# Block 1 of a graph network: score tiles left of the diagonal by transposing kept copies

### What does this kernel compute?

```python
h = relu(layernorm(x))                         # input of layer 1
h = einsum('bnc,cd->bnd', h, W) + b_lin
scores = einsum('bnd,bmd->bnm', h, h) * graph[None]   # h with itself: symmetric before the mask
scores = where(scores == 0.0, -1e16, scores)
attention = softmax(scores, axis=2)
x = x + einsum('bnm,bmd->bnd', attention, h) + b
```

### What does the change do?

Of the scores of unit u only the tiles on and right of the diagonal are multiplied. ScalarE copies the tiles right of the diagonal from PSUM to a new SBUF buffer (`upper`), ahead of the in-place sum, and later units get the tiles left of the diagonal as transposes of these copies. In the table the power step pw0 moves to the first half of unit 1 and ot0 from unit 2 to the first half of unit 3. The wait of the first unit's scores is now tied to the step hT1.

```diff
--- before.py
+++ after.py
@@ -29,7 +29,7 @@
 
 
 
-AUX1 = {1: ([], ["pw0"]), 2: ([], ["ot0"]), 3: ([], ["pw1"]), 4: (["h0T0"], ["h0T1"]), 5: (["hT0"], ["hT1"]),
+AUX1 = {1: (["pw0"], []), 3: (["ot0"], ["pw1"]), 4: (["h0T0"], ["h0T1"]), 5: (["hT0"], ["hT1"]),
         6: (["hrow0"], ["norm"]), 7: (["ot1"], ["hrow1"])}
 LN_AT = (0, 1)
 SCALE_AT = 2
@@ -506,6 +506,7 @@
         hrow = sb("hrow", [P, 2, T, D], F32)
         z = sb("z", [P, 2, N], BF16)
         prob = sb("prob", [P, 2, N], F32)
+        upper = sb("upper", [P, P * T * (T - 1) // 2], F32)
         top = sb("top1", [P, T], F32)
         nmax = sb("nmax", [P, T], F32)
         den = sb("den", [P, 2, T], F32)
@@ -551,6 +552,7 @@
         aux_ready = sem("aux_ready")
         aux_free = sem("aux_free")
         s_ready = sem("s_ready")
+        upper_kept = sem("upper_kept")
         z_done = sem("z_done")
         zfar_done = sem("zfar_done")
         top_done = sem("top_done")
@@ -579,6 +581,7 @@
         scores = [banks[:, 2 * k:2 * k + 2, :].rearrange("p a n -> p (a n)") for k in range(2)]
 
         PER = 11
+        right_of = [P * (i * (T - 1) - i * (i - 1) // 2) for i in range(T)]
         PW = 2
         SYM_POOL = 3
         VSTEPS = 5 * PW + 1
@@ -832,6 +835,12 @@
                 nc.scalar.activation(prob[:, u % 2, :], scores[u % 2], ACT.Exp, bias=nmax[:, u:u + 1],
                                      accum_out=den[:, par, u:u + 1]).then_inc(exp_done, 1)
 
+            def keep_upper(U, u):
+
+                act.wait_ge(z_done, U + 1)
+                nc.scalar.activation(upper[:, right_of[u]:right_of[u] + P * (T - 1 - u)], scores[u % 2][:, P * (u + 1):N],
+                                     ACT.Copy).then_inc(upper_kept, 1)
+
             def evac_hi(ub, u):
                 U = ub * T + u
                 act.wait_ge(thi_ready, U + 1)
@@ -865,6 +874,8 @@
                 for u in range(T):
                     if bk != 0 or u >= 1:
                         exp_unit(U0 + u - 1, (u - 1) % T, par if u >= 1 else 1 - par)
+                    if u < T - 1:
+                        keep_upper(U0 + u, u)
                     for s in pieces[u][0]:
                         aside(s)
                     if bk != 0 or u >= 2:
@@ -944,6 +955,8 @@
             def max_unit(U, u):
 
                 hold(zfar_done, U + 1)
+                if u < T - 1:
+                    dve.wait_ge(upper_kept, U // T * (T - 1) + u + 1)
                 nc.vector.tensor_tensor_reduce(scores[u % 2], scores[u % 2], z[:, u % 2, :], 1.0, -3.0e38, ALU.add, ALU.max,
                                                top[:, u:u + 1]).then_inc(top_done, 1)
                 if not isinstance(U, int) or U >= T:
@@ -1135,9 +1148,15 @@
                 else:
 
                     pe.wait_ge(adjT_copied, 2 * U + 2)
-                for k in range(2):
-                    ins = nc.tensor.matmul(scores[u % 2][:, HALF * k:HALF * (k + 1)], hT[:, par, P * u:P * (u + 1)],
-                                           hT[:, par, HALF * k:HALF * (k + 1)], start=True, stop=True)
+                if u > 0:
+                    pe.wait_ge(upper_kept, U // T * (T - 1) + u)
+                for i in range(u):
+                    c = right_of[i] + P * (u - i - 1)
+                    nc.tensor.transpose(scores[u % 2][:, P * i:P * (i + 1)], upper[:, c:c + P], ident[:, :])
+                for lo, hi in ((P * u, HALF), (max(HALF, P * u), N)):
+                    if lo < hi:
+                        ins = nc.tensor.matmul(scores[u % 2][:, lo:hi], hT[:, par, P * u:P * (u + 1)], hT[:, par, lo:hi],
+                                               start=True, stop=True)
                 ins.then_inc(s_ready, 1)
 
             def transpose_unit(U, u):
@@ -1208,7 +1227,7 @@
                 for u in range(T):
                     if u == 0:
 
-                        pe.wait_ge(aux_free, base(bt) - (2 if bk == 0 else 3))
+                        pe.wait_ge(aux_free, 4 if bt == 0 else base(bt - 1) + lists(0 if bt == 1 else None)[1].index("hT1") + 1)
                     scores_unit(U0 + u, u, par)
                     aside(0, u)
                     if bk != 0 or u >= 2:
```

### Where does the old version spend its time?

How to read it: one execution, slowest core, us unless ns; L and a number is a source line. 1 busy time by engine, 2 the same in 40 slices (tenths; PEclk the granted TensorE clock), 3 DMA queues, 4 the chain that set the end, 5 groups by cost and what they waited for, 6 DMA issues and landing times.

```text
span 1243.4 us, 25633 instructions
## 1 busy us (share of the span) xinstructions
PE 1137.4 (91%) x10166; PEld 754.3 (61%) x10166; DVE 813.4 (65%) x1709; ACT 789.8 (64%) x1436; POOL 535.7 (43%) x835
## 2 busy tenths in 40 slices
PE   5699999999997689999999999999999999997685
PEld 3355665566665366576676576677667667654454
DVE  4876777677674347766756765675685676675374
ACT  3355554555441377867877877887795796877462
POOL 3433333333441124255555556547437627534401
PEclk9799999999999699999999999999999999999797
DMA  7001011101100200201200300400400210120100
GB/s 211 1 18 35 1 35 34 35 1 36 34 18 1 76 2 19 60 2 35 77 2 20 93 1 2 111 2 2 111 2 2 77 36 2 45 68 1 34 1 17
DMA packets 64213, 42.26 MB, mean 34 GB/s; under 512 B 2272, under 2 KB 61024, under 8 KB 64096
## 3 DMA queue, kind: packets, MB, share of 16 engines
q1 hardware_dynamic: 64096, 40.64, 11.7%
HBM read 21.76 MB, written 12.58 MB: 28 GB/s over the span
## 4 chain that ended last, share of the span: by engine, by line
PE 49%; ACT 9%; POOL 3%; DVE 3%; issue 1%; DMA 1%; SPq 0%; ACTq 0%; DVEq 0%; POOLq 0%
PE banks L1944 14%; PE banks L1933 9%; PE banks L1960 8%; PE banks L444 6%; ACT prob L1595 4%; PE banks L436 2%; PE banks L472 2%; PE banks L1917 2%; DVE prob L1744 1%; PE banks L429 1%; ACT pt L1605 1%; PE banks L1909 1%; ACT pt L1616 1%; PE banks L1901 1%; POOL post L293 1%
## 5 line engine op out<-in xcount | busy, mean ns | idle before, releaser
L1744 DVE CUSTOM_DVE_ANT_0 prob<-banks,off 128x1024 f32<-128x1024 f32 x256 | 306.8, 1219 | 134.0 <-PE banks L1933 133.6
L1595 ACT ACTIVATE prob<-prob,ntop 128x1024 f32<-128x1024 f32 x256 | 295.4, 1154 | 19.4 <-DVE ntop L1744 18.5
L1944 PEld LDWEIGHTS banks<-ident,prob 128*128 128x128 f32 x2048 | 227.6, 142 | 118.8 <-issue 63.0
L1944 PE MATMUL banks<-ident,prob 128*128 128x128 f32 x2048 | 276.2, 278 | 16.3 <-ACT pt L1605 13.3
L1933 PE MATMUL banks<-qk 32*128 32x512 f32 x512 | 147.7, 653 | 11.5 <-DMA kswap<-qk 6.4
L1933 PE MATMUL banks<-kswap,qswap 32*128 32x512 f32 x512 | 147.7, 653 | 0.0
L1605 ACT ACTIVATE pt<-banks 128x512 f32<-128x512 f32 x148 | 88.4, 597 | 92.9 <-PE banks L1944 92.4
L757 POOL TENSOR_SCALAR z<-z 128x1024 bf16<-128x1024 bf16 x64 | 67.1, 1048 | 153.2 <-DVE z L941 152.9
L1139 PE MATMUL banks<-hT 128*128 128x512 f32 x256 | 126.3, 617 | 5.2 <-ACT prob L832 3.7
L1616 ACT ACTIVATE pt<-banks 128x512 f32<-128x512 f32 x192 | 115.2, 600 | 24.6 <-PE banks L1944 24.6
L832 ACT ACTIVATE prob<-banks,nmax 128x1024 f32<-128x1024 f32 x64 | 71.2, 1113 | 90.0 <-DVE nmax L953 89.6
(11 more groups left out here) (201 smaller groups left out, 1772.9 us busy)
## 6 DMA issues: line engine op xcount, KB each, us to landing
xin<-in_x SPq DMA_DIRECT2D x8, 512.0 KB, 5.1
pt<-in_adj SPq DMA_DIRECT2D x8, 512.0 KB, 10.3
after_block<-xn SPq DMA_DIRECT2D x8, 512.0 KB, 3.5
h1x<-after_block SPq DMA_DIRECT2D x8, 512.0 KB, 4.5
x_of_two_batches<-h1x SPq DMA_DIRECT2D x8, 512.0 KB, 3.2
qswap<-qk SPq DMA_DIRECT2D x16, 256.0 KB, 3.8
hid<-x_of_two_batches SPq DMA_DIRECT2D x7, 512.0 KB, 5.4
hid<-after_block SPq DMA_DIRECT2D x7, 512.0 KB, 4.0
```

The source lines that it names most:

```text
L1595: nc.scalar.activation(prob[:, u % SLOTS, :], prob[:, u % SLOTS, :], ACT.Exp, bias=ntop[:, u:u + 1], scale=-1.0, accum_out=den[:, par, u:u ...
L1744: nc.vector.tensor_tensor_reduce(prob[:, u % SLOTS, :], scores[u % 2], off[:, u // H, :], 1.0, 3.0e38, ALU.add, ALU.min, ntop[:, u:u + 1]) ...
L1944: ins = nc.tensor.transpose(banks[:, BANK_T + half, P * q:P * (q + 1)], prob[:, u % SLOTS, P * t:P * (t + 1)], ident[:, :])
```

### How long did it take before?

| | |
|---|---|
| median of 3 runs | 1243.63 us (1242.17 to 1244.23) |
| the profiled execution | 1245.2 us, span 1243.4 us, granted clock 0.97 |
| TensorE (PE) busy | 1137.4 us, 91% of the span |
| VectorE (DVE) | 813.4 us, 65% |
| ScalarE (ACT) | 789.8 us, 64% |
| GpSimd (POOL) | 535.7 us, 43% |

### What was expected?

The prediction took TensorE to set the pace in block 1: 2.7 us saved a batch, 21 us over eight, less 2 to 4 us for waits and the last batch, giving 1225 us, range 1217 to 1238 us.

### What happened to the run time?

Change in run time: -1.3%.

The kernel takes 1225.7 us (1225.3 to 1229.38) against 1243.04 us for the kernel before in the same measurement: ratio of the means 0.9867, 95% interval 0.9845 to 0.9888, faster by about 17 us.

A forecast was written before the change was run, and what follows sets the result against it.

The forecast's parts named there:

- TensorE's time comes off the end: Block 1, 80 to 320 us: TensorE busy 80.00 of 80 us, so its saved time shortens the kernel unless new waits arise.
- 2.7 us a batch: TensorE scores: 28 of 64 tiles become transposes, saving 28 x 0.106 = 3.0 us a batch, less 0.3 us.
- the 0.3 us: Two products only 128 columns wide: 190 ns weight loads exceed 0.107 us of columns, perhaps giving back 0.3 us a batch.
- The price is the distance of starts, not a record's duration: TensorE tiles priced from starts of gapless instruction groups: 0.215 us multiplied, 0.109 us transposed.
- ScalarE has room for the copies: ScalarE, busy about 42 of 80 us: seven added copies, 3584 columns, take about 4.2 us a batch, which it has free.
- The copy of row 0: Tightest copy: mask 1.22 us and copy about 1.0 us, against 0.87 + 1.72 us of TensorE work before it is wanted.
- The moved helper steps cost nothing by themselves: Helper steps moved in the table fill units in TensorE's order and cost nothing by themselves.
- The rival to the forecast: ScalarE's mask wait delays TensorE half a microsecond in 56 copying units: 28 us against 21 saved, near 1251 us; slower: 0.10.
- Over eight batches: Block 1: the saving of 2.7 us a batch counted in all eight batches, 21 us.
- The 4 of 80 us: Last batch: TensorE already idles for 4 of 80 us, covered by the 2 to 4 us allowance.
- 21 us less 2 to 4 us: Whole kernel: 21 us saved over eight batches, less 2 to 4 us in all for waits and the last batch.

### Why was the prediction right, and where its steps missed?

The main cause: in the six steady batches TensorE is busy without a gap at a granted clock of 1.00, and 28 of 64 score tiles of a batch now cost it about half. A batch fell from 42.44 to 39.56 us; with these tiles multiplied again, and all else of the change kept, it took 42.39 us and the kernel 1246.85 us beside 1244.42 us for the kernel before.

- **TensorE's time comes off the end: right.** It was and stayed busy for 80.00 of 80 us in the steady stretches.
- **2.7 us a batch: right in kind, a little low.** The sum took a multiplied f32 tile at 0.215 us and a transposed one at 0.109 us from starts, less 0.3 us for the weight loads of two products only 128 columns wide. Measured were 2.87 us. The mis-sized term is the 0.3 us: no time shows for these loads. In unit 3 a wide product follows, and 640 columns take 209.71 - 208.63 = 1.08 us, 1.075 us at 0.215 us a tile; in unit 7 of the last batch the narrow product takes 351.48 - 351.26 = 0.22 us. In unit 7 of a steady batch 0.36 us pass (230.07 - 229.71), but there the next group, the output's transposes, waits for VectorE to release its bank; the profile puts 0.16 us before their weight load on that. The Trainium skill, page "FP8 and Floating Point Precision", section "TensorE Precision Notes", says that a true FP32 product is four passes through the array. The trace agrees: 512 columns take 0.86 us, 4.0 cycles a column at the granted 2.4 GHz. A transposed f32 tile takes 0.109 us, 2.0 cycles a column.
- **The price is the distance of starts, not a record's duration: right.** A transpose's record lasts 273 ns, and a batch's 28 of them would have seemed to cost 7.6 us; their starts are 0.11 us apart. The Trainium skill, page "TensorE: Matmul & The Clock Gate", section "Part 4: PE-mode transpose", gives about 275 ns for a 128 x 128 bf16 transpose in a kernel's context. The f32 records here have that length, but pipelined they cost less than half of it.
- **ScalarE has room for the copies: right.** Seven copies of 0.92 down to 0.28 us take 4.2 us a batch, as forecast, and cost no time in a steady batch. The copy of row 0, named as the tightest of them, ended at 198.13 us, 0.2 us before TensorE took it.
- **"The moved helper steps cost nothing by themselves": right as a cost, but it missed what they are worth.** With the moves and the copies and all tiles multiplied, a steady batch took 42.39 us against 42.44 us before, so the moves cost nothing there. In the change they are what keeps TensorE free of waits: with the power step, the output's transposes and the first unit's wait put back as they were, the change took 1235.33 us, ratio 0.9925 to before where the whole change has 0.9867. In that run the output step came ahead of a mask on VectorE and pushed mask, copy and normalization back by about its 1.1 us, and the step that transposes the normalized rows waited for them in each steady batch, 7.1 us in six. The rival to the forecast, that ScalarE makes TensorE wait behind the mask (put at half a microsecond in 56 units, 28 us), was thus real in one unit of a batch, and the table had to be moved to keep it out.
- **"Over eight batches": wrong step.** The saving was counted in batch 0 as well, where TensorE was busy for only 34.87 of 45.91 us. There the copies tie unit 1 to the first mask (a wait of 8.79 us), and the batch took 1.63 us longer instead of 2.9 us less. Without the copies in batch 0 alone it took 45.40 us instead of 47.54 us; how much of this is a lower granted clock (0.79 with the copies, 0.85 without) is not separated. The last batch gave 1.82 us instead of 2.87; a wait of TensorE for GpSimd's parts of the convolution grew from 0.21 to 1.55 us there. The 4 of 80 us that the forecast took for idle time of the last batch lie mostly behind it: in the batch itself TensorE was busy for 43.98 of 44.88 us.
- **Why the number fits so well.** The forecast was 21 us less 2 to 4 us; in the trace the batches give 17.24 + 1.82 - 1.63 = 17.4 us, and the medians 17.3 us. The losses at both ends were larger than allowed for, the steady batches gave more, and the misses nearly cancel: that it fits within a microsecond is luck.

What stays open: the profiled execution of the change is 3.7 us longer than the median of its runs, and one trace can't say which stretch that is. Its first scores start at 27.79 us, those of the other four traces at 26.34 to 27.17 us, so some of it seems to lie ahead of block 1.

### What carries over to other kernels?

Where an engine is busy without a gap at full clock, its own time is worth its full price, and a half-price way to the same data on the same engine pays if the helper work lies on an engine with room. Multiply such a saving only by the repetitions in which that engine is the limit; the first and last ones often wait for something else. When a new step is put into an in-order engine, look at each queue behind it: with helper steps left in their old places, one of them 1.1 us long on VectorE, more than a third of this gain was gone.

### What did the runs show of the hardware beyond what was expected?

A 128-column f32 product costs about its width, though it comes as two records whose weight loads last 190 ns each, and half of 0.215 us is only 0.107 us: 0.22 us of 1.08 us in unit 3, where a wider one with the same weights follows, and 0.22 us in unit 7 of the last batch, where transposes follow. The trace has the two loads of unit 7 in a steady batch within 0.30 us, not 0.38, so they overlap.

The four f32 records after a power step took 1.80 us before, not 1.72 us, as the start of the next group shows in the timeline of the kernel before:

```profile
333.65 1.96 PE L1139 MATMUL banks<-hT 128*128 128x512 f32 x4
335.45 1.04 PE L1150 MATMUL banks<-ident,prob 128*128 128x128 f32 x8
```

Three of eight units had this before (two power steps and the norm step), so they had some 0.08 us more each to give. About half of that remains after the change: the eight transposes behind the first power step take 202.48 - 201.57 = 0.91 us, not 0.87 us.
